# Moving the jump of each engine, a direct first half of h, and another order behind the last products

## The edit

The tile stage and all of PE's work now stand ahead of the jump, and only the rows stage of SyncE, POOL, ACT and DVE stands behind it. For the first four tiles POOL folds the factor 8 into the scale, and ACT writes `h_hi` straight from x, then h once more into PSUM for `h_lo`; the two-halves start of tile 0 is gone. The warm-up has 16 products instead of 18. ACT's rows stage begins with a one-column copy. In DVE's rows stage `add_rows(0)` moves behind the next block's spread, block 2's spread moves ahead of the last block's rows, and DVE makes block 2's `nmr` in place of POOL.

```diff
+DIRECT = 4
-WARM_UP = 18
+WARM_UP = 16
...
-        all_rows = own_rows(nc, dram, own, psum, stored, flag_made, ctx)
+        finish_rows = own_rows(nc, dram, own, psum, stored, flag_made, ctx)
         for engine in engines:
-            engine.br("rows_start")
+            engine.br("rows_end")
...
-        nc.switch_bb("rows_start")
-        all_rows()
+        nc.switch_bb("rows_end")
+        finish_rows()
...
-        def sync_first(sp):
+        def sync_loads(sp):
...
-        def sync_loads(sp):
...
-        def pool_first():
+        def pool_tiles(pool):
             nc.gpsimd.memset(minus_half[:], -0.5).then_inc(half_made, 1)
-
-        def pool_tiles(pool):
...
-            pool.wait_ge(var_done, 1)
-            nc.gpsimd.tensor_scalar(first_var[:], mv[:, 0, 1:2], H_SCALE ** -2, 1.0, ALU.mult, ALU.mult
-                                    ).then_inc(first_var_made, 1)
-            pool.wait_ge(first_var_made, 1)
-            nc.gpsimd.tensor_tensor(rstd[:, 0:1], first_var[:], minus_half[:], ALU.pow).then_inc(rstd_done, 1)
-            for t in range(1, T):
+            for t in range(T):
                 of = slice(t, t + 1)
                 pool.wait_ge(var_done, t + 1)
-                nc.gpsimd.tensor_tensor(rstd[:, of], mv[:, t, 1:2], minus_half[:], ALU.pow).then_inc(rstd_done, 1)
+                if t < DIRECT:
+                    nc.gpsimd.tensor_scalar(first_var[:, of], mv[:, t, 1:2], H_SCALE ** -2, 1.0, ALU.mult, ALU.mult
+                                            ).then_inc(first_var_made, 1)
+                    pool.wait_ge(first_var_made, t + 1)
+                    nc.gpsimd.tensor_tensor(rstd[:, of], first_var[:, of], minus_half[:], ALU.pow).then_inc(rstd_done, 1)
+                else:
+                    nc.gpsimd.tensor_tensor(rstd[:, of], mv[:, t, 1:2], minus_half[:], ALU.pow).then_inc(rstd_done, 1)
                 pool.wait_ge(rstd_done, t + 1)
                 nc.gpsimd.tensor_scalar(nmr[:, of], mv[:, t, 0:1], rstd[:, of], -1.0, ALU.mult, ALU.mult
...
-            block_bias(2)
...
             def make_h(t):
-                act.wait_ge(stat_done, t)
+                act.wait_ge(stat_done, t + 1)
                 if t >= H_RING:
                     act.wait_ge(h_lo_made, t - H_RING + 1)
                 nc.scalar.activation(h32[t % H_RING], x[:, t, :], ACT.Relu, bias=nmr[:, t:t + 1],
                                      scale=rstd[:, t:t + 1]).then_inc(h_made, 1)
 
+            def h_high_direct(t):
+                act.wait_ge(stat_done, t + 1)
+                nc.scalar.activation(h_hi[:, t % RING, :], x[:, t, :], ACT.Relu, bias=nmr[:, t:t + 1],
+                                     scale=rstd[:, t:t + 1]).then_inc(h_hi_made, 1)
+
             def h_high(t):
                 ring_free(t)
-                act.wait_ge(h_made, t)
+                act.wait_ge(h_made, t + 1)
                 nc.scalar.activation(h_hi[:, t % RING, :], h32[t % H_RING], ACT.Copy, scale=H_SCALE
                                      ).then_inc(h_hi_made, 1)
 
+            load_adj(0, act)
             act.wait_ge(constants, 1)
             nc.scalar.activation(sign[:, 0, 0:1], ones[:], ACT.Copy)
-            adj_high(0)
-            act.wait_ge(first_h_made, 1)
-            nc.scalar.activation(h_hi[:, 0, HALF:D], first_h[:, HALF:D], ACT.Relu).then_inc(h_hi_made, 1)
-            for t in range(1, T):
+            for t in range(T):
                 if A_STEPS[A_STEP_OF[t]][0] == t:
                     adj_high(A_STEP_OF[t])
+                if t < DIRECT:
+                    h_high_direct(t)
                 make_h(t)
-                h_high(t)
+                if t >= DIRECT:
+                    h_high(t)
                 if t in COUNTS:
                     count_ones(act, COUNTS[t])
...
+            nc.scalar.activation(first_of_rows[:], minus_limit[:], ACT.Copy)
...
+            def h_low(t):
+                dve.wait_ge(h_made, t + 1)
+                dve.wait_ge(h_hi_made, t + 1)
+                nc.vector.scalar_tensor_tensor(out=h_lo[:, t % RING, :], in0=h32[t % H_RING],
+                                               scalar=1.0 if t < DIRECT else H_SCALE,
+                                               in1=h_hi[:, t % RING, :], op0=ALU.mult, op1=ALU.subtract
+                                               ).then_inc(h_lo_made, 1)
+
...
-            dve.wait_ge(rstd_done, 1)
-            nc.vector.tensor_scalar(first_h[:], x[:, 0, :], mv[:, 0, 0:1], rstd[:, 0:1], ALU.subtract, ALU.mult
-                                    ).then_inc(first_h_made, 1)
-            dve.wait_ge(first_h_made, 1)
-            nc.vector.tensor_scalar(h_hi[:, 0, 0:HALF], first_h[:, 0:HALF], 0.0, None, ALU.max
-                                    ).then_inc(first_high_made, 1)
             x_spread(1)
             x_variance(1)
-            dve.wait_ge(h_hi_made, 1)
-            dve.wait_ge(first_high_made, 1)
-            nc.vector.scalar_tensor_tensor(out=h_lo[:, 0, :], in0=first_h[:], scalar=0.0, in1=h_hi[:, 0, :],
-                                           op0=ALU.max, op1=ALU.subtract).then_inc(h_lo_made, 1)
-            x_spread(2)
-            x_variance(2)
-            adj_low(1)
-            for t in range(1, T):
+            for t in range(T):
...
-            add_rows(0)
-
             add_product(1)
             linked(x1_spread(1))
             block_variance(1)
             dve.wait_ge(parts_joined, 1)
             nc.vector.bn_aggr(mv[:, T + LAST, :], spread_acc).then_inc(block_var[LAST], 1)
+            add_rows(0)
 
             dve.wait_ge(product_done[2], 1)
             nc.vector.bn_stats(block_spread[:, 2, 0:6], products[2][0][1])
+            dve.wait_ge(product_done[2], 2)
+            linked(nc.vector.bn_stats(block_spread[:, 2, 6:12], products[2][1][1]))
+            block_variance(2)
+            add_rows(1)
+            dve.wait_ge(block_rstd[2], 1)
+            nc.vector.tensor_scalar(nmr[:, T + 2:T + 3], mv[:, T + 2, 0:1], rstd[:, T + 2:T + 3], -1.0, ALU.mult,
+                                    ALU.mult).then_inc(block_nmr[2], 1)
 
             s = T + LAST
             dve.wait_ge(block_rstd[LAST], 1)
...
             nc.vector.scalar_tensor_tensor(out=rows_last[:], in0=h2_last[:], scalar=0.0, in1=x1_last[:],
                                            op0=ALU.max, op1=ALU.add).then_inc(rows_made[LAST], 1)
-
-            dve.wait_ge(product_done[2], 2)
-            linked(nc.vector.bn_stats(block_spread[:, 2, 6:12], products[2][1][1]))
-            block_variance(2)
-            add_rows(1)
             dve.wait_ge(act_counted, len(CHUNKS))
             nc.vector.tensor_reduce(ones_of_row[:], ones_seen[:], AX.X, ALU.add).then_inc(ones_summed, 1)
             add_rows(2, 0)
...
-            pe.wait_ge(a_lo_made, 1)
-            pe.wait_ge(first_high_made, 1)
-            for c in range(C // 2):
-                times_high(0, c)
-            pe.wait_ge(h_hi_made, 1)
-            for c in range(C // 2, C):
-                times_high(0, c)
-            pe.wait_ge(h_lo_made, 1)
-            for c in range(C):
-                mm = times_low(0, c)
-            mm.then_inc(tile_used, 1)
-            for t in range(1, T - 2):
+            for t in range(T - 2):
...
-        sync_first(nc.sync)
-        pool_first()
-        load_adj(0, nc.scalar)
-        dve_first(nc.vector)
-
-        def all_rows():
-            sync_loads(nc.sync)
-            pool_tiles(nc.gpsimd)
-            act_tiles(nc.scalar)
-            dve_tiles(nc.vector)
-            pe_products(nc.tensor)
-            pe_rows(nc.tensor)
+        sync_loads(nc.sync)
+        pool_tiles(nc.gpsimd)
+        act_tiles(nc.scalar)
+        dve_tiles(nc.vector)
+        pe_products(nc.tensor)
+        pe_rows(nc.tensor)
+
+        def finish_rows():
             sync_stores(nc.sync)
             pool_rows(nc.gpsimd)
             act_rows(nc.scalar)
             dve_rows(nc.vector)
 
-        return all_rows
+        return finish_rows
```

More of the change, by code:

```diff
@@ L149, in own_rows @@
         adjT = sb("adjT", [P, T, R], F32)
-        first_h = sb("first_h", [P, D], F32)
         h_hi = sb("h_hi", [P, RING, D], F16)
@@ L176, in own_rows @@
         mv = sb("mv", [P, SETS, 2], F32)
-        first_var = sb("first_var", [P, 1], F32)
+        first_var = sb("first_var", [P, DIRECT], F32)
         rstd = sb("rstd", [P, SETS], F32)
@@ L186, in own_rows @@
         minus_limit = sb("minus_limit", [P, 1], F32)
+        first_of_rows = sb("first_of_rows", [P, 1], F32)
         g_acc = [psum[:, c, 0:R] for c in range(C)]
@@ L223, in own_rows @@
         stat_done = sem("stat_done")
-        first_h_made = sem("first_h_made")
-        first_high_made = sem("first_high_made")
         h_made = sem("h_made")
@@ L299, in sync_stores @@
             store_block(sp, 0, slice(0, D), 1)
+            store_block(sp, 1, slice(0, D), 1)
             first, rows = BLOCKS[LAST]
@@ L303, in sync_stores @@
                          ).then_inc(stored[LAST], 16)
```

(21 more changed lines are left out.)

## The program it belongs to

```python
def reference(x, adj, L0_gnn_weight, L0_gnn_bias, ...):
    h = jnp.maximum(_layernorm(x, axis=-1), 0.0)
    x = x + (jnp.matmul(adj, jnp.matmul(h, L0_gnn_weight)) + L0_gnn_bias)
    h = jnp.maximum(_layernorm(x, axis=-1), 0.0)
    # attn: softmax over scores masked by (1.0 - adj).astype(bool), diagonal set to 1e-7
    x = x + (attn.sum(axis=0) / HEADS) @ h
    return x
# x is 3327 x 512, adj 3327 x 3327, float32
```

## Where the time went without the edit

| what | value |
|---|---|
| time, median of 3 runs | 91.09 us (90.67 to 91.41) |
| the profiled execution's own time | 90.39 us |
| its span on the core shown, the slowest | 89.3 us (the eight cores: 84.7 to 89.3) |
| busy PE, DVE, ACT, POOL | 72.1, 61.6, 61.2, 46.3 us |
| mean granted TensorE clock | 0.958 of full speed; 0.83 between 20 and 30 us |
| DMA share of the 16 engines, 10 to 12 us | 0.17 (8 to 10 us: 0.77; 30 to 45 us: 1.00) |
| first product of the tile stage begins, last ends | 12.12 us, 72.16 us |
| ACT makes its last h_hi, DVE its last h_lo, until | 66.04 us, 66.83 us |
| spacing of tiles on PE in the steady state | 2.11 us for each tile |
| the 18 warm-up products | 6.36 to 12.29 us |

### Profiler output for the unedited kernel

One profiled execution on the slowest core, in us unless ns is written; L12 is line 12 of the kernel. 1 busy time (PEld: TensorE's weight loads), 2 busy tenths in 40 slices (PEclk: granted clock), 3 DMA queues, 4 the chain that ended last, 5 costly groups with the idle time before them and its releaser, 6 DMA issues.

```text
span 89.3 us, 1741 instructions; the slowest of 8 cores (84.7 to 89.3 us)
## 1 busy us (share of the span) xinstructions
PE 72.1 (81%) x432; PEld 38.9 (43%) x432; DVE 61.6 (69%) x136; ACT 61.2 (68%) x98; POOL 46.3 (52%) x88
## 2 busy tenths in 40 slices
PE   0039997996299999999999999999999999992000
PEld 0013453552145555555555555555555545581000
DVE  3006598970899999999999999999850085665731
ACT  0017219923997999999999999999950199993240
POOL 1054357550065656367797898797999100304230
PEclk9999999999859999999999999999999999999955
DMA  0899519889999999999999970000000000003043
GB/s 6 184 230 229 147 38 302 144 252 332 350 315 335 329 330 340 345 337 333 313 331 313 276 129 9 0 0 0 0 7 0 0 0 0 11 0 117 0 147 117
DMA packets 6150, 14.85 MB, mean 166 GB/s; under 512 B 756, under 2 KB 2164, under 8 KB 6004
## 3 DMA queue, kind: packets, MB, share of 16 engines
q1 hardware_dynamic: 5844, 14.31, 52.9%
q10 hardware_dynamic: 288, 0.34, 1.4%
HBM read 13.80 MB, written 0.85 MB: 164 GB/s over the span
## 4 chain that ended last, share of the span: by engine, by line
PE 53%; issue 10%; ACT 10%; DMA 9%; SPq 8%; DVE 4%; POOL 3%; DVEq 0%; ACTq 0%; POOLq 0%
PE psum L600 18%; PE psum L601 18%; PE psum L604 16%; DMA adjT<-adjT_own 9%; SPq L257 6%; ACT sign L378 5%; POOL rstd L355 2%; SPq L261 2%; ACT h_own L432 2%; ACT g_hi L426 1%; SPq L253 1%; ACT psum L400 1%; DVE block_spread L535 1%; DVE x_own L531 1%; ACT h_hi L406 1%
## 5 line engine op out<-in xcount | busy, mean ns | idle before, releaser
L600 PE MATMUL psum<-a_hi,h_hi 128*128 128x416 f16 x104 | 36.1, 347 | 3.1 <-ACT h_hi L406 3.1
L601 PE MATMUL psum<-a_lo,h_hi 128*128 128x416 f16 x104 | 36.1, 347 | 0.0
L604 PE MATMUL psum<-a_hi,h_lo 128*128 128x416 f16 x104 | 22.6, 342 | 0.0
L326 POOL TENSOR_TENSOR rstd<-mv,minus_half 128x1 f32<-128x1 f32 x25 | 14.3, 572 | 16.0 <-DVE mv L473 16.0
L469 DVE BATCH_NORM_STATS2 bn<-x 128x6 f32<-128x512 f32 x26 | 17.8, 686 | 4.9 <-DMA x<-x_own 4.9
L400 ACT ACTIVATE psum<-x,nmr,rstd 128x512 f32<-128x512 f32 x25 | 19.4, 775 | 2.5 <-POOL nmr L328 2.4
L485 DVE SCALAR_TENSOR_TENSOR h_lo<-psum,h_hi 128x512 f16<-128x512 f32 x25 | 17.1, 683 | 1.4 <-ACT h_hi L406 1.4
L406 ACT ACTIVATE h_hi<-psum 128x512 f16<-128x512 f32 x25 | 14.9, 597 | 2.3
L479 DVE SCALAR_TENSOR_TENSOR a_lo<-adjT,a_hi 128x832 f16<-128x832 f32 (+1 forms) x15 | 13.7, 911 | 3.6 <-ACT a_hi L393 3.0
L600 PEld LDWEIGHTS psum<-a_hi,h_hi 128*128 128x128 f16 x104 | 10.3, 99 | 12.3 <-issue 4.5
L328 POOL TENSOR_SCALAR nmr<-mv,rstd 128x1 f32<-128x1 f32 x25 | 12.3, 492 | 4.3 <-POOL rstd L326 4.3
(11 more groups left out here) (68 smaller groups left out, 60.2 us busy)
## 6 DMA issues: line engine op xcount, KB each, us to landing
x<-x_own SPq DMA_DIRECT2D x9, 512.0 KB, 17.0
adjT<-adjT_own SPq DMA_DIRECT2D x11, 416.0 KB, 17.5
x<-x_own SPq DMA_DIRECT2D x7, 256.0 KB, 5.3
w_raw<-w SPq DMA_DIRECT2D x1, 1024.0 KB, 16.2
adjT<-adjT_own SPq DMA_DIRECT2D x3, 208.0 KB, 3.8
out<-rows_out SPq DMA_DIRECT2D x2, 256.0 KB, 2.1
x<-x_own SPq DMA_DIRECT2D x2, 128.0 KB, 4.4
bias<-b SPq DMA_DIRECT2D x1, 256.0 KB, 18.5
```

The costliest lines, as they stand in the source:

```text
L326: nc.gpsimd.tensor_tensor(rstd[:, of], mv[:, t, 1:2], minus_half[:], ALU.pow).then_inc(rstd_done, 1)
L600: nc.tensor.matmul(g_acc[c], hi, a_hi[:, t % RING, :], start=(t == 0), stop=False)
L601: nc.tensor.matmul(g_acc[c], hi, a_lo[:, t % RING, :], start=False, stop=False)
L604: return nc.tensor.matmul(g_acc[c], h_lo[:, t % RING, c * P:(c + 1) * P], a_hi[:, t % RING, :], start=False, stop=(t == T - 1))
```

## A guess before measuring

PE was taken to pace the tile stage at 2.11 us a tile, with 5.2 us of stalls. The terms summed as 91.1 - 3.8 (start) - 2.0 (DVE's order) + 1.0 (ACT) + 0.7 (PE's jump) = 87.0 us, range 84.9 to 89.3.

## On the chip

Run time went down by 6.6%.

The kernel after takes 85.34 us (median of 4 runs, 84.63 to 85.93) against 91.12 us before: a ratio of 0.934, 95% interval 0.927 to 0.942, so 5.8 us less. The forecast was 87.0 us, 84.9 to 89.3. The profiled execution took 85.14 us. Medians are over all executions and ratios over the undisturbed ones alone, which leaves out one of 85.93 us here, one of 89.33 us of the kernel with SyncE's jump alone moved, one of 94.01 us of the kernel after in the last set of runs, and in that set all but one of the kernel before, so that its two kernels are compared with each other only.

What follows compares the result with a forecast made beforehand.

Steps and rivals of the forecast that it cites:

- the jump at the start: Tile stage: most of 5.2 us of stalls put down to the early jump; moving it behind the tiles nets 3.8 us less.
- The start of tile 0: Start of the tile stage: with the jump moved behind the tiles, tile 0 begins perhaps 0.7 us sooner.
- A loss of 1.5 us: Before tile 0: PE may warm up from about 2 us, then idle, putting that tile at the lower clock.
- The stalls between tiles: Tile stage: unbroken loads remove PE's 2.56 us wait, about 1.5 us of lower clock and a short wait at tile 1.
- DVE's order behind the last products: Rows stage: `add_rows(0)` holds up block 1's product and block 2's spread ends late; the new order brings about 2.0 us.
- PE's late jump: End of the kernel: PE's jump follows its last product near 84 us and may outlast the last store; 0.7 us charged.
- ACT's jump in mid-kernel: Before g_hi: ACT has 5.16 us for a jump, perhaps a table load, and the copy; 1.0 us charged.
- The strongest way to slower: ACT's smaller lead costs 4.1 us, PE's jump 1 us, the start wins only 1.5: 92.7 us; slower by over 1%: 0.05.

## Afterwards

### Why the prediction was right, and where its terms were off

The kernel became 5.8 us faster (91.12 to 85.34 us); the forecast was 4.1 us less, 87.0 us. The direction and the main cause were right. Several terms were mis-sized, and their errors partly cancelled, which is luck.

**The main cause, the jump at the start, was right.** In the kernel before each engine jumped to new code early, and then stood for 2.5 to 6 us. The profile gives "issue" as the cause, which means that no other engine and no transfer is seen to release it, or for DVE on some cores the name of a transfer. With SyncE's jump alone moved behind its loads the kernel took 86.57 us instead of 91.94 us: the stream of loads has no hole, and the tile stage falls from 57.0 to 54.4 us in the mean of the cores. That one move has a ratio of 0.939 to the kernel before (0.933 to 0.945), the whole change one of 0.934 (0.927 to 0.942), each to the kernel before in its own set of runs. In the profiled executions all the rest of the change takes another 2.0 us off the slowest core (85.7 to 83.7 us). In the mean of the cores it wins 3.0 us ahead of tile 0 and 2.4 us in the rows stage, and gives back 0.6 us in the tile stage, 0.9 us ahead of g_hi and 1.9 us at the end. The Trainium skill's page "Runtime: NRT & Kernel Launch", section "Instruction fetch mechanics", says that a taken branch whose target isn't in the prefetched window waits for a DMA fetch of that code. The traces agree: between 0 and 6 us the queues of code moved 4 packets on core 3 of the kernel before and none in the kernel after. The rows of the kernel before:

```profile
q14 instruction: 3, 0.02, 3.3%
q8 instruction: 1, 0.02, 1.8%
```

**Its size was off: forecast 3.8 us, measured 4.9 us in the mean of the cores.** Three parts stand in that term, and none was of the right size.

- The start of tile 0 was forecast 0.7 us sooner, without a reason, and came 2.9 us sooner (11.66 to 8.79 us in the mean). In the kernel before tile 0 began on every core as the warm-up ended, and the warm-up could only begin behind PE's own jump (5.98 us on core 1, 1.87 us after). Just behind that limit lay DVE. Its first work on x began at 7.47 us on core 1, after 4.9 us of idle time under the name of the transfer of x. With only SyncE's jump moved it began at 7.10 us, with all jumps moved and the same start of tile 0 at 5.48 us, so most of that idle time was DVE's own jump. The warm-up also has two products fewer, and what those are worth alone wasn't measured.
- A loss of 1.5 us was forecast, because PE would idle before tile 0 and run it at the lower clock. It didn't come. The warm-up did begin at 2 us as feared, but its 16 products took 6.16 us (the 18 before took 5.93 us), so it ended at 8.41 us, just ahead of tile 0. Even where PE then waited 2.0 us, on core 2, its clock stayed at 1.00.
- The stalls between tiles were forecast to give back about 4.6 us (the wait of 2.56 us, 1.5 us of lower clock, a short wait at tile 1). The tile stage became 2.0 us shorter in the mean, and with SyncE's jump alone moved 2.6 us, on core 1 as in the mean. The forecast took core 1, where the wait of 2.56 us cost the clock as well; core 5 of the same execution waited 2.37 us and kept it. And new waits came: in the kernel after PE waits for tile 0's `h_lo`, 1.16 us on core 1 and 0.59 us on core 3.

**The slowest core won more than the mean core.** The mean span fell by 4.5 us, the slowest by 5.6 us. The stalls had varied from core to core (tile stages of 54.8 to 58.5 us), and the metric takes the worst; after, they lie between 54.3 and 55.8 us. The sum was made for the slowest traced core, and put its gain too low all the same.

**DVE's order behind the last products: forecast 2.0 us, measured 2.4 us within the rows stage.** The stretch from the first g_hi (ACT's first step of the rows stage) to the issue of the last store fell from 16.3 to 13.9 us on every core; with the old order put back it was 16.3 us again. In the time of the whole kernel the order was worth less, as PE's late jump shows.

**ACT's jump in mid-kernel: forecast 1.0 us, measured 0.9 us.** Between its last tile and g_hi, ACT needs 2.0 us for the jump, 1.28 us for a table load and 0.2 us for the copy, and g_hi starts 1.49 us instead of 0.61 us behind the start of the last low products. The table load has the 1283 ns that the Trainium skill's page "ScalarE: Activation LUTs", section "What ACT_TABLE_LOAD costs", states.

**PE's late jump: forecast 0.7 us, measured 1.9 us.** The prediction took this jump and DVE's new order for terms that simply add. They don't. PE's last product, which sums the counted ones for the flag, has the jump behind it, and the end came 4.0 to 4.8 us after that product on every core where it stood ahead of the jump. With the old order kept, the late jump made the stretch behind the last store 0.7 us longer (1.89 to 2.56 us when the jumps moved), just as forecast. The new order brings the last store forward by 2.4 us but PE's last product by 0.8 us only (13.97 to 13.21 us behind g_hi), and there the stretch is 3.80 us. With that product put behind the jump it was 2.38 us and the kernel took 83.31 us, so 1.4 us are the late jump's. The other 0.5 us belong to the last store, which lands 2.3 us after its issue in the new order and 1.8 us in the old one, when PE's jump is out of the way. So most of what the new order won was given back at the end: from g_hi to the end the kernel before has 18.2 us and the kernel after 17.7 us. With the old order and the product behind the jump the kernel took 84.66 us, as much as the kernel after beside it (84.85 us).

**The strongest way to slower came true in one half.** The fear was that ACT, with the stalls gone, would lead PE by only 2.3 us, so that jump, table load and copy (6.4 us) would hold up the rows stage by 4.1 us. On the slowest core the lead fell to 2.5 us: the last h_hi ends at 62.48 us and g could have been taken at about 65.0 us (the last low products begin at 64.41 us, and ACT followed them by 0.61 us before). But jump, table load and copy took 3.5 us, so 1.0 us was lost there and not 4.1.

**The direct h_hi of the first four tiles is worth nothing that shows.** With the jumps moved, the old order kept and the old two-halves start, tile 0 begins at 8.6 us in the mean, and at 8.8 us with the direct one; the spans are 83.9 and 84.2 us in the mean.

### What to carry to other kernels

A jump of an engine costs microseconds of standing still, so put each engine's jump where that engine has slack of its own: not while SyncE feeds the loads, and not behind an engine's last instruction when that instruction is among the last of the kernel. Try the jump of the engine that feeds the loads by itself first; here it alone brought a ratio of 0.939, against 0.934 for the whole change. When several engines are idle early with "issue" or with a transfer as the cause, compare how long they have been idle since their own last instruction before believing the name of the transfer. After shortening the chain that ends last, look for the next thing that ends beside it; here a 0.2 us product with a jump behind it took back 1.4 of 2.4 us, and a store that lands later another 0.5 us.

### What the runs showed of the hardware that was not expected

- Jumps cost 1.9 to 2.1 us in mid-kernel, when the DMA engines are idle (ACT, all eight cores), and 2.5 to 6.0 us at the start, when loads fill them (POOL 2.5 us on core 4 and 3.0 us on core 1; SyncE 4.6 us on core 1, 6.0 us on core 5; ACT itself 4.9 us on core 1). That the loads delay the fetch of code fits this, but no run took the loads away, so it stays argued. The Trainium skill's page "Advanced Engine Details and Errata", section "Control Flow Timing", gives about 51 ns for a branch; what the engines stood behind these jumps is about 40 times that and more.
- After its jump in mid-kernel ACT loads its table again, though it runs the same functions there as the kernel before does without such a load: 1.28 us at 64.60 us in the kernel after.
- An idle PE doesn't always lose its clock at once, and the length of one wait doesn't decide it. In the kernel before, 2.56 us of waiting on core 1 was followed by 3.6 us at a mean granted clock of 0.55, and 2.20 us on core 4 by a clock of 0.50 too, but 2.19 us on core 3 and 2.37 us on core 5 by none; in the kernel after, 1.96 us of waiting on core 2 by none.

The windows view of the kernel before, core 1 (busy us of PE, PEld, DVE, ACT, POOL, then granted clock, DMA share, GB/s):

```profile
24.00:27.60 3.60, 3.58 (x12) 1.64 (x13) 3.39 (x8) 3.20 (x5) 2.05 (x4) 0.55 1.02 322
```

and of the kernel after, core 2, from the start of tile 0 on:

```profile
9.00:11.00 2.00, 1.97 (x11) 1.01 (x12) 1.47 (x4) 2.00 (x4) 1.44 (x4) 1.00 1.00 261
```
